# Attention inside a two-layer network: the turn of a finished head's context moved one unit earlier, to the front of the unit

### Which function is being tuned?

```python
B, S, D = X.shape            # 1, 1024, 256
H = NUM_HEADS                # 16
Dh = D // H                  # 16
...
Q, K, V = jnp.split(qkv, 3, axis=-1)
...
Q, K = (_rope(Q), _rope(K))
scores = jnp.einsum('bhqd,bhkd->bhqk', Q, K) / jnp.sqrt(jnp.float32(Dh))
probs = jax.nn.softmax(scores, axis=-1)
ctx = jnp.einsum('bhqk,bhkd->bhqd', probs, V)
ctx = ctx.transpose(0, 2, 1, 3).reshape(B, S, D)
out = jnp.einsum('bsd,df->bsf', ctx, W_out)
return out + X
```

### What was edited?

`U_CTX` becomes 3 instead of 4, and on TensorE `turn_ctx` is issued at the front of its unit, ahead of the first query score, instead of between the unit's two key scores. ScalarE's `take_ctx`, which uses the same constant, moves from the end of its part of unit 4 to that of unit 3. Everything else stays.

```diff
         UNITS = NT * NH
         K_LAG, W_LAG = 13, 2
-        U_MAX, U_CTX, U_NORM, U_COPY = 2, 4, 7, 7
+        U_MAX, U_CTX, U_NORM, U_COPY = 2, 3, 7, 7
         FIRST_TURN = NT + U_MAX
         SLOTS_ALL = NH + 2
...
                 for n, u, g, kk, w in units():
                     if u == U_MAX and 1 <= n <= NH:
                         turn_max(n - 1)
+                    if u == U_CTX and 3 <= n:
+                        turn_ctx(n - 3)
                     if g is not None:
                         score_rows_q(g, 0)
                     if kk is not None:
                         score_rows_k(kk, 1)
-                    if u == U_CTX and 3 <= n:
-                        turn_ctx(n - 3)
-                    if kk is not None:
                         score_rows_k(kk, 0)
                     if g is not None:
                         score_rows_q(g, 1)
```

### What did one profiled run look like?

The page is one execution under the profiler, slowest core; times in us unless marked ns, Lnnn a source line. Parts: engine busy times, 40 slices in busy tenths (PEclk is TensorE's granted clock), DMA queues, the critical chain, the costliest instruction groups (busy, mean ns, idle before and its releaser), DMA issues. The chain is left out here.

```text
span 1090.1 us, 18619 instructions
## 1 busy us (share of the span) xinstructions
PE 1028.6 (94%) x6437; PEld 814.3 (75%) x6437; DVE 791.0 (73%) x1789; ACT 674.2 (62%) x1235; POOL 507.2 (47%) x457
## 2 busy tenths in 40 slices
PE   7999999989999998699999999999889999999997
PEld 5433333347788987689988999899789878888997
DVE  5788998837656856899899999998667555333843
ACT  4478888756644346778777887788556344333454
POOL 3252321114047661677777676767606000536644
PEclk9999999989999998899999999999899999999999
DMA  3534434105214300352122221220010123654200
GB/s 92 89 64 58 73 49 72 41 24 172 87 43 147 63 1 8 114 184 73 54 64 78 93 64 54 80 81 31 15 36 26 45 58 85 159 157 141 90 20 20
DMA packets 80633, 79.28 MB, mean 73 GB/s; under 512 B 29320, under 2 KB 67676, under 8 KB 80540
## 3 DMA queue, kind: packets, MB, share of 16 engines
q1 hardware_dynamic: 80228, 77.66, 26.9%
q10 hardware_dynamic: 312, 0.43, 0.3%
HBM read 65.51 MB, written 1.28 MB: 61 GB/s over the span
## 5 line engine op out<-in xcount | busy, mean ns | idle before, releaser
L672 ACT ACTIVATE attn_probs<-attn_rows_k 128x512 f32<-128x512 f32 x256 | 133.8, 598 | 37.6 <-PE attn_rows_k L524 37.4
L760 DVE TENSOR_REDUCE attn_row_max<-s_sum 128x1 f32<-128x512 f32 x171 | 111.3, 681 | 17.1 <-PE s_sum L510 16.0
L524 PE MATMUL attn_rows_k<-attn_q_stack,attn_k_stack 50*128 50x512 f32 x256 | 94.2, 457 | 9.2 <-ACT attn_probs L672 9.2
L2872 DVE TENSOR_TENSOR late_mids<-late_mids,late_bank 128x512 f32<-128x512 f32 (+1 forms) x50 | 34.4, 687 | 78.7 <-PE late_bank L67 75.7
L65 PE MATMUL late_bank<-net_x_part_low,late_w_T 128*128 128x512 f32 (+1 forms) x192 | 77.9, 406 | 0.0
L66 PE MATMUL late_bank<-net_x_part_low,late_w_T 128*128 128x512 f32 (+1 forms) x192 | 76.1, 396 | 0.0
L67 PE MATMUL late_bank<-net_x_part_low,late_w_T 128*128 128x512 f32 (+1 forms) x192 | 76.0, 396 | 0.0
L1537 POOL TENSOR_TENSOR gold_mids<-gold_mids,gold_weight 128x512 f32<-128x512 f32 x32 | 51.9, 1659 | 48.6 <-DMA gold_weight<-gold_weights 48.6
L510 PE MATMUL s_sum<-attn_k_stack,attn_q_stack 48*128 48x512 f32 x171 | 72.6, 468 | 1.7 <-DMA attn_q_stack<-s_part 1.3
L2777 ACT ACTIVATE late_mids<-late_bank 128x512 f32<-128x512 f32 (+1 forms) x50 | 29.9, 597 | 69.6 <-PE late_bank L67 69.6
L2973 POOL TENSOR_TENSOR late_mids<-late_mids,late_raw_w_T_last 128x512 f32<-128x512 f32 x22 | 30.0, 1384 | 88.6 <-DMA late_raw_w_T_last<-top_weights 88.6
(11 more groups left out here) (459 smaller groups left out, 3532.1 us busy)
## 6 DMA issues: line engine op xcount, KB each, us to landing
lin_mix<-decay_sums SPq DMA_DIRECT2D x16, 512.0 KB, 3.9
lin_q_dec<-decay_sums SPq DMA_DIRECT2D x16, 512.0 KB, 5.3
gold_weight<-gold_weights SPq DMA_DIRECT2D x16, 256.0 KB, 3.5
attn_k_stack<-s_part SPq DMA_DIRECT2D x30, 128.0 KB, 3.6
s_raw_ring<-in_L_ffn_Wg SPq DMA_DIRECT2D x12, 256.0 KB, 2.8
s_raw_ring<-in_L_ffn_Wu SPq DMA_DIRECT2D x12, 256.0 KB, 3.2
attn_q_stack<-s_part SPq DMA_DIRECT2D x32, 64.0 KB, 2.4
gold_raw_w_down<-in_L_ffn_Wd SPq DMA_DIRECT2D x1, 2048.0 KB, 12.9
```

Source lines behind the costliest of these rows:

```text
L524: pe.matmul(ps_k[n % 3][:, :], k_stack[rows, h % SLOTS, t * P:(t + 1) * P], q_stack[rows, h % SLOTS, :], start=True, stop=True).then_inc(s ...
L672: act.activation(probs[:, kk % PB, side * HALF:(side + 1) * HALF], ps_k[n % 3][:, :], ACT.Exp)\
L760: dve.tensor_reduce(row_max[:, tile, half:half + 1], ps_q[n % 3][:, :], axis=AX, op=ALU.max)\
```

### How long did it take before?

| | before |
|---|---|
| time, median of 3 runs | 1092.6 us (1091.91 to 1093.66) |
| span of the profiled execution | 1090.1 us |
| mean granted TensorE clock | 0.982 |
| PE busy | 1028.6 us (94%) |
| DVE busy | 791.0 us (73%) |
| ACT busy | 674.2 us (62%) |
| POOL busy | 507.2 us (47%) |

### What did the forecast say?

VectorE was taken to set attention's pace; 0.45 to 0.66 us more idle time against 0.21 us won back gave about +0.25 us a head, +3.5 us over fourteen heads: 1095.5 us, range 1090.5 to 1099.0, chance of slower 0.59.

### Did it help?

Run time went up by 0.69%.

| | before | after |
|---|---|---|
| time, median | 1092.6 us | 1099.05 us (1097.1 to 1101.57, 6 runs) |
| ratio to before | | 1.0069, 95% interval 1.0042 to 1.0098 |
| span of the profiled execution | 1090.1 us | 1099.7 us |
| mean granted TensorE clock in it | 0.982 | 0.977 |

The kernel became slower, by about 6.5 us (the two medians alone give a ratio of 1.0059, inside the interval). I had forecast slower, but 2.9 us of it, with a range that ended at 1099.0 us.

A forecast was written before the change was run, and what follows sets the result against it.

The forecast's parts named there:

- nothing hides the turns behind the context sums: Attention, new place: the four turns, 0.66 us of TensorE, stand unhidden between context sums and the awaited query score.
- VectorE then idles 0.45 to 0.66 us more: Attention, at the new place of the turns: VectorE's added idle time a head, ahead of the query score.
- 0.21 us comes back later in the head: Attention, old place of the turns: VectorE's idle time behind the context sums returns from 0.42 us to its usual 0.21 us.
- the net is +0.25 us a head: Attention: added idle time less the time won back, +3.5 us over the fourteen heads turned inside the loop.
- VectorE sets the pace: Steady stretch of attention: sixteen row maxima of about 0.64 to 0.68 us fill most of an 11.3 us head.
- its wait for the query score is the price: Attention: VectorE already waits 0.21 us for this query score; the turns ahead of it add 0.45 to 0.66 us.
- the key scores might decide for the other side: Attention: second key score 0.6 us sooner; 0.3 us a head kept would give about 1088.5 us; chance of faster 0.19.
- the two effects might cancel: Attention: VectorE's and ScalarE's waits are coupled through the same short buffer rings; chance of a time within 0.2%: 0.22.
- the copy of the maxima is in time: Attention, ScalarE: its copies of the maxima end at 182.13 us, so the earlier turns find the bank free.
- moving the take of the context is neutral: Attention, ScalarE: its take of the turned context merely moves one unit forward; no cost was given.
- nothing outside attention changes: Rest of the kernel: outside the attention stage no change of time was expected.

### Why the change made the kernel slower, and why the prediction fell short

Attention goes through eight units a head. In each, TensorE makes two query scores, whose row maxima VectorE takes, and two key scores, whose exponentials ScalarE takes; in every even unit it adds up context sums as well. A head takes the time from one joining of its row maxima to the next.

**The main cause, shown.** The four turns of a context stand in a place of the head that has room for 0.21 us of their 0.59 us: directly behind the context sums of unit 2 and ahead of the first query and first key score of unit 3. Both scores start 0.59 us later. Two chains start from them, one through VectorE's row maximum to the second query score of unit 4, one through ScalarE's exponential to the second key score of unit 4, and both end within 0.02 us of each other, where the next context sums stand behind them in TensorE's order. In the kernel before, these chains had 0.21 us of room (their ends would have let TensorE go 5.05 us into the head, and it came there at 5.26 us, held by the turns themselves, which stood there between the key scores of unit 4). 0.59 - 0.21 = 0.38 us is paid a head; measured were 11.67 against 11.28 us. It shows as TensorE waiting 0.32 us for ScalarE ahead of the second key score of unit 4, where it had not waited before. Thirteen heads with turns beside the row maxima move the trace from 0.31 to 5.22 us of offset, and the end of attention from 236.3 to 241.9 us.

**The runs that isolate it.** With the turns at the front of unit 4 instead, or in unit 3 but between its two key scores, a head took 11.29 us and the ratio to before was 0.9994 and 0.9995. With the turns where the change puts them and only ScalarE's take of the context put back it took 11.69 us. With the first query score alone ahead of the turns it took 12.08 us, with the first key score alone ahead of them 12.10 us: sparing either engine does not help, since the other chain alone holds the context sums, and splitting the pair of scores, which otherwise start 0.01 us apart, adds 0.43 us. With the turns made twice a head took 12.12 us, 0.45 us more for 0.43 us of additional turns (one execution).

**The prediction, point by point.**

- That nothing hides the turns behind the context sums, that VectorE then idles 0.45 to 0.66 us more, and that 0.21 us comes back later in the head: right. It idled 0.81 instead of 0.21 us there, 0.60 us more, and 0.21 instead of 0.42 us in unit 5.
- That the net is +0.25 us a head: this step failed. The term was mis-sized. The sum took the least of its own bounds (0.45 - 0.21) where nearly the full length was due: 0.60 - 0.21 = 0.39 us. The least bound, 0.45 us, takes VectorE's usual idle time of 0.21 us there as room; it was none, for the 0.60 us came on top of it. Over attention 5.2 us were measured (5.5 us of offset at its end less the 0.3 us before the first turn), not 3.5; the forecast time was cut once more, to 2.9 us above the median before.
- That VectorE sets the pace, and its wait for the query score is the price: only half of it. (The 6.4 us of waits taken as small were those for one of the names of the buffers, and of about eleven heads, not thirteen, since the last row maxima are joined at 213.69 us; with the other name they are 9.4 us before and 13.1 us after.) With that query score on time and the key score late, the head was 0.8 us longer than before. ScalarE's chain binds as well, in the same place.
- That the key scores might decide for the other side, since their wait is 27.8 us in all: wrong. With the change ScalarE's idle time at this place grew, from 0.89 to 1.50 us, because the key score is put back together with the query score. The second key score of unit 4, which was to come 0.6 us sooner, came 0.39 us later (5.63 instead of 5.24 us into the head).
- That the two effects might cancel: they cannot, for both chains are put back by the same turns.
- That the copy of the maxima is in time, and that moving the take of the context is neutral: right, the latter by the run with 11.69 us a head.
- That nothing outside attention changes: borne out within the spread. 5.2 us of the 6.5 us lie in attention, which alone would have given 1097.8 us, inside the range of the forecast. The rest is of the size by which executions of one kernel differ. In the profiled ones TensorE ran a stretch near 803 us at a granted clock of 0.52 after the change and at 1.00 before it, which moved the offset from 5.8 to 8.3 us. But 39 executions of the changed kernel took 1094.1 to 1107.8 us, mean 1100.6 us, and 38 of the kernel before, run beside the experiments, 1089.4 to 1103.6 us, mean 1095.3 us: 5.3 us more, with a standard error of 0.75 us, which is attention's part. The mean clocks of the two sets are 0.977 and 0.978, so that the later end of attention makes low stretches likelier is not seen there, nor excluded. The six executions behind the 1092.6 us lay at the fast side of what that kernel does, and that is luck. 5.3 us is a ratio of 1.0048, within the interval.

### What carries over to other kernels?

Before moving a small job on the pacing engine, mark for each slot when the instruction behind it could go at the earliest and when it does go; what is paid is the job's length less that room. Idle time of the next engine that is there in every round is no such room: behind the context sums VectorE already idled 0.21 us, and the delay came on top of it. Follow all chains that leave the delayed slot, not only that of the engine that shows the waits: with two of equal length, the one that is not spared holds the rest by itself. Keep instructions that run side by side next to each other in the order.

### What did the runs show of the hardware?

- Two score matmuls of 48 and 50 rows on different partitions start within 0.01 us and take the time of one: the turns behind such a pair started 0.43 us after it, and behind a single query score 0.43 us after that as well. With the turns between the two, the second starts later by an additional 0.43 us.
- Four fp32 turns of 128x128 hold the next matmul back 0.59 us, eight 1.02 us. So 0.43 us are four turns themselves, and by estimate from these two numbers some 0.16 us come once with the group.
- In seven of the eight traces of this case the granted clock falls to its lower level, 1.2 GHz, at 51 to 54 us, ahead of anything that the change moves (behind 67 us), for a length that differs between executions, though TensorE was at 2.4 GHz in the windows of 3 us before and busy 2.4 to 2.9 us of each. In the trace with the turns behind the first key score it stayed down to about 69 us, and the head in which this falls took 16.95 us; with the turns behind the first query score it did not fall at all, and the same head took 10.93 us; in the kernel before it was down from about 53 to 60 us and the head took 13.67 us. One window of the first and of the second:

```profile
62.00:65.00 3.00, 3.00 (x14) 0.90 (x14) 1.36 (x3) 0.98 (x2) 0.00 (x0) 0.50 0.88 111
```

```profile
62.00:65.00 3.00, 2.69 (x24) 0.86 (x16) 2.59 (x6) 2.85 (x6) 0.25 (x2) 1.00 0.89 107
```

TensorE started 14 matmuls in 3 us at 0.50 and 24 at 1.00. Such a stretch can outweigh a change of this size in one pair of traces, so the change is read from the head period, which in the steady stretch held to 0.03 us (11.27 to 11.30 us before, 11.66 to 11.68 us after), but for one head that is 0.3 to 0.4 us longer in both. The Trainium skill ("TensorE: Matmul & The Clock Gate", section "What's actually happening") says of a kernel's start that the number of matmuls at the lower clock varies from run to run of the same kernel. The traces here show such a variation further into a kernel, with 10.93 to 16.95 us for the same head.
